# Summing the residual and the recurrence by an accumulating transfer ahead of the turn on TensorE

**Profile.** How to read it: one execution, slowest core, us unless ns; L and a number is a source line. 1 busy time by engine, 2 the same in 40 slices (tenths; PEclk the granted TensorE clock), 3 DMA queues, 4 the chain that set the end, 5 groups by cost and what they waited for, 6 DMA issues and landing times.

```text
span 1137.2 us, 19013 instructions
## 1 busy us (share of the span) xinstructions
PE 1041.6 (92%) x6408; PEld 756.7 (67%) x6408; DVE 1031.3 (91%) x1978; ACT 969.8 (85%) x1479; POOL 540.1 (47%) x276
## 2 busy tenths in 40 slices
PE   5989999999999999999999999999999999996554
PEld 3656677667767776777766766777677766774443
DVE  2537999999999999999999999999999999999974
ACT  3388998999999998999999999999999899987532
POOL 0113455545554564546455554555455554554341
PEclk9799999999999999999999999999999999987777
DMA  2100010110201110110111101020111011110111
GB/s 45 51 6 27 18 60 20 34 59 23 68 22 61 35 55 24 32 63 19 59 35 60 35 28 51 28 67 18 61 34 61 21 33 35 35 34 18 34 35 51
DMA packets 49260, 44.17 MB, mean 39 GB/s; under 512 B 3465, under 2 KB 49164, under 8 KB 49164
## 3 DMA queue, kind: packets, MB, share of 16 engines
q1 hardware_dynamic: 49164, 42.95, 12.0%
HBM read 12.27 MB, written 30.67 MB: 38 GB/s over the span
## 4 chain that ended last, share of the span: by engine, by line
PE 56%; ACT 28%; issue 10%; DVE 4%; DMA 1%; POOL 0%; SPq 0%; ACTq 0%; POOLq 0%; DVEq 0%
PE work L446 14%; PE work L435 11%; PE hbank L411 8%; PE hbank L380 7%; PE work L460 5%; PE work L457 4%; ACT centred L604 4%; ACT L586 3%; ACT out_sb L623 3%; ACT quant_t L611 3%; ACT resid L556 2%; ACT ga L596 2%; PE hbank L404 2%; ACT ga L579 2%; ACT L596 2%
## 5 line engine op out<-in xcount | busy, mean ns | idle before, releaser
L1025 POOL TENSOR_TENSOR rstd<-var_eps,minus_half 117x4 f32<-117x4 f32 x64 | 121.5, 1899 | 340.4 <-DVE var_eps L853 340.4
L446 PE MATMUL work<-normed,gate_w 128*128 128x468 f32 x512 | 248.4, 590 | 19.3 <-ACT gx L579 12.7
L435 PE MATMUL work<-frames_t,w_centred 128*128 128x468 f32 x512 | 234.9, 582 | 1.0 <-ACT frames_t L546 0.7
L1031 POOL TENSOR_TENSOR scaled<-centred,factor 117x1024 f32<-117x1024 f32 x64 | 173.2, 2706 | 84.3 <-DVE factor L883 84.3
L1018 POOL TENSOR_TENSOR ratio<-cum 128x936 f32<-128x936 f32 x64 | 150.6, 2353 | 70.0 <-DVE cum L801 70.0
L457 PEld LDWEIGHTS work<-w_mean,frames_t 128*117 128x117 f32 x1024 | 138.3, 184 | 62.8 <-issue 61.5
L411 PE MATMUL hbank<-f_hi,quant_t 128*117 128x256 f32 x512 | 146.4, 319 | 14.7 <-ACT quant_t L611 14.1
L460 PE MATMUL work<-inv_d_col,squares 128*117 128x1 f32 x1024 | 142.1, 243 | 0.0
L623 ACT ACTIVATE out_sb<-hbank,mean_out 117x256 f32<-117x256 f32 x256 | 109.4, 491 | 37.8 <-PE hbank L411 37.8
L411 PE MATMUL hbank<-f_lo,quant_t 128*117 128x256 f32 x512 | 136.1, 299 | 0.0
L411 PEld LDWEIGHTS hbank<-f_hi,quant_t 128*117 128x117 f32 x512 | 100.9, 197 | 51.3 <-ACT quant_t L611 51.3
(11 more groups left out here) (116 smaller groups left out, 2214.1 us busy)
## 6 DMA issues: line engine op xcount, KB each, us to landing
out_dram<-out_sb SPq DMA_DIRECT2D x64, 468.0 KB
raw<-x_dram SPq DMA_DIRECT2D x15, 708.0 KB
raw<-x_dram SPq DMA_DIRECT2D x4, 177.0 KB
ratio<-L_tok_W_dram SPq DMA_DIRECT2D x1, 256.0 KB, 2.8
rec<-L_ffn_weight_dram SPq DMA_DIRECT2D x1, 256.0 KB
gate_w<-L_attn_ig_w_dram SPq DMA_DIRECT2D x8, 4.0 KB, 1.9
gate_w<-L_attn_ag_w_dram SPq DMA_DIRECT2D x8, 4.0 KB, 1.7
ident<-ident_dram SPq DMA_DIRECT2D x1, 64.0 KB, 2.2
```

Of the source, the lines that this page charges most:

```text
L435: last = mm(o[:, 0:UNIT], w_centred[:, k, m * P:(m + 1) * P], frames_t[:, q % 2, :, 2 * k:2 * k + UNIT // 2], start=(k == 0), stop=(k == 1))
L446: mm(o[:, 0:UNIT], gate_w[:, g, k, :], normed[:, row.parity, k, u * UNIT:(u + 1) * UNIT], start=True, stop=True).then_inc(signal, 1)
L1025: g.tensor_tensor(rstd2[:, :], var_eps[:, :], minus_half[0:TILE, :], ALU.pow).then_inc(rstd2_done, 1)
L1031: g.tensor_tensor(scaled.rearrange("p t (b c) -> p (t b) c", c=BW), centred.rearrange("p t (b c) -> p (t b) c", c=BW), factor[:, :].unsque ...
```

**Old kernel.**

| | before |
|---|---|
| median of the runs | 1138.39 us |
| the profiled execution's own time | 1138.95 us |
| its span in the trace | 1137.2 us |
| TensorE matmul (PE) busy | 1041.6 us (92%) |
| VectorE (DVE) busy | 1031.3 us (91%) |
| ScalarE (ACT) busy | 969.8 us (85%) |
| GpSimd (POOL) busy | 540.1 us (47%) |
| mean share of the 16 DMA engines, data queue | 12.0% |
| chain that ended last: PE, ACT, issue, DVE | 56%, 28%, 10%, 4% |

**Reference program.**

```python
def reference(x, ...):
    h = _L0_tok_ref(x, W, b)                 # frames of 256, hop 64, window, @ W + b
    h = h + _L0_attn_ref(_layernorm(h), ...) # residual + recurrence
    h = h + _L0_ffn_ref(_layernorm(h), ...)  # residual + x_q @ w_q^T + bias
    return h

# _rglru, the recurrence, over time t:
#   a = exp(-8 * sigmoid(gate_a) * softplus(a_param))
#   p = cumprod(a), p_prefix = max(shifted p, 1e-7)
#   h = p_prefix * cumsum(x * sigmoid(gate_x) * sqrt(max(1 - a*a, 1e-7)) / p_prefix)
# _L0_ffn_ref: blocks of 32 channels, each scaled by a power of two from its largest
# magnitude, rounded to 4-bit values, scaled back, then the matrix product
```

**Modification.** The residual and the recurrence are added before the turn: once both halves of a unit of the recurrence are done, GpSimd issues a transfer from `rec` onto `resid` (both in SBUF) that adds, and `turn_h2` waits for it and turns `resid` alone. `resid` becomes a ring of ten units (before: two rows, eight units). The orders of all engines' streams and of the rotating PSUM banks are new: the loop body runs over single units (steps 16 to 65) with another order and other lags, and ahead of it and behind it stand written-out orders. The arithmetic instructions of DVE, ACT and POOL are the same ones as before, and their sizes too.

```diff
+HELD = 10
-        resid = sb("resid", [P, 2, HALVES, FRAMES])
+        resid = sb("resid", [P, HELD, HALVES, UNIT])
...
             def turn_h2(row, q, half):
                 n = row.v * UNITS + q
-                pe.wait_ge(rec_done, (n + 1) * HALVES)
+                pe.wait_ge(h2_added[n % 2], 16 * (n // 2 + 1))
 
                 wait(pe, out_done, (n - 2) * TILES + 2 * half + 2)
                 for t in (2 * half, 2 * half + 1):
-                    at = q * UNIT + t * TILE
-                    for source in (resid[:, row.parity], rec):
-                        for k in range(HALVES):
-
-                            first = source is not rec and t % 2 == 0 and k == 0
-                            last = mm(hbank[0:TILE, 2 * (q % 2) + half, (t % 2) * D + k * P:(t % 2) * D + (k + 1) * P],
-                                      source[:, k, at:at + TILE],
-                                      ident[:, :], is_transpose=True, start=first, stop=False,
-                                      skip_group_check=True)
+                    for k in range(HALVES):
+
+                        last = mm(hbank[0:TILE, 2 * (q % 2) + half, (t % 2) * D + k * P:(t % 2) * D + (k + 1) * P],
+                                  resid[:, n % HELD, k, t * TILE:(t + 1) * TILE], ident[:, :], is_transpose=True,
+                                  start=(t % 2 == 0 and k == 0), stop=False, skip_group_check=True)
                 last.then_inc(h2_turned, 1)
...
             def residual(row, q, m):
...
                 if m == 0:
-                    wait(act, h2_turned, ((row.v - 2) * UNITS + q + 1) * 2)
+                    wait(act, h2_turned, (row.v * UNITS + q - HELD + 1) * 2)
...
             def recurrence(row, u, k):
...
-                wait(dve, h2_turned, (n - UNITS + 1) * 2)
+                if n >= UNITS:
+                    dve.wait_ge(h2_added[n % 2], 16 * ((n - UNITS) // 2 + 1))
...
+            def residual_added(row, u):
+                n = row.v * UNITS + u
+                pool.wait_ge(rec_done, (n + 1) * HALVES)
+                g.dma_start(resid[:, n % HELD, :, :], rec[:, :, u * UNIT:(u + 1) * UNIT],
+                            accum_op=ALU.add).then_inc(h2_added[n % 2], 16)
...
+            def body(s):                       # GpSimd's stream; the other engines' alike
+                q, at = s % UNITS, spot(s)
+                if q == 2:
+                    at(11, difference)
+                elif q == 3:
+                    at(11, difference)
+                at(8, rstd1_of)
+                at(16, scale_down)
+                at(14, residual_added)
+                at(15, rstd2_of)
+                if q == 0:
+                    at(10, difference)
+                elif q == 3:
+                    at(15, move_means)
+                    at(10, difference)
```

More of the change, by code:

```diff
@@ L63 @@
 TINY = 1e-28
-def behind(q, lag):
-    return -((q - lag) // 4), (q - lag) % 4
+OPEN, CLOSE = 16, 66
 RING = [
-    ("proj0", 2, 2, 0), ("quant", 1, 4, 1), ("proj1", 2, 2, 2), ("audio", 3, 2, 0), ("rstd", 1, 2, 1),
[6 rows of a table removed]
-    ("proj0", 1, 1, 0), ("quant", 0, 3, 1), ("proj1", 1, 1, 2), ("audio", 2, 1, 0), ("rstd", 0, 1, 1),
-    ("gate1", 3, 2, 2), ("gate0", 3, 2, 0), ("gate2", 3, 2, 1), ("gate3", 2, 2, 2),
+    [
+        ("gate0", 9), ("gate1", 8), ("proj0", 5), ("quant", 15), ("proj1", 5), ("audio", 4), ("rstd", 6),
+        ("gate2", 7),
+    ],
+    [
+        ("gate2", 9), ("proj0", 5), ("quant", 15), ("proj1", 5), ("audio", 4), ("rstd", 6), ("gate1", 7),
+        ("gate3", 8), ("gate3", 6),
+    ],
+    [
+        ("gate0", 9), ("gate2", 8), ("gate0", 8), ("proj0", 5), ("quant", 15), ("proj1", 5), ("audio", 4),
+        ("rstd", 6),
+    ],
+    [
+        ("gate3", 9), ("gate2", 8), ("gate1", 8), ("proj0", 5), ("quant", 15), ("proj1", 5), ("audio", 4),
+        ("rstd", 6), ("gate3", 7), ("gate1", 6), ("gate0", 7),
+    ],
+]
+OPENING_FILLS = [
[11 rows of a table added]
+]
+CLOSING_FILLS = [
[3 rows of a table added]
+    ("quant", 53), ("proj1", 63), ("rstd", 62), ("gate2", 61, 60), ("quant", 54), ("rstd", 63), ("gate1", 62),
+    ("gate3", 61, 63), ("gate0", 61), ("gate2", 62), ("gate0", 62), ("quant", 55), ("gate3", 62),
+    ("gate2", 63), ("gate1", 63), ("quant", 56), ("gate0", 63), ("quant", 57, 58, 59, 60, 61, 62, 63),
 ]
@@ L93, in back, with fills, bank_of @@
         return Row(self.v - n)
[L96 to L101, removed]
-def bank_use(row, what, n):
[L106 to L113, removed]
+def fills():
+    order = [(what, n) for what, *units in OPENING_FILLS for n in units]
+    for s in range(OPEN, CLOSE):
+        order += [(what, s - lag) for what, lag in RING[s % UNITS]]
+    order += [(what, n) for what, *units in CLOSING_FILLS for n in units]
+    return {fill: (i % ROTATING, i // ROTATING + 1) for i, fill in enumerate(order)}
+FILLS = fills()
+def bank_of(row, what, n):
+    return FILLS[what, row.v * UNITS + n][0]
+def bank_use(row, what, n):
+    return FILLS[what, row.v * UNITS + n][1]
 def program(nc, x, tok_w, tok_b, a_param, ig_w, ig_b, ag_w, ag_b, ffn_w, ffn_b, delta_w, delta_act,
@@ L259, in program, with steps, on, spot @@
         N_CONSTS = 7
[L260 to L274, removed]
+        def steps(opening, body, closing):
+            opening()
+            for s in range(OPEN, CLOSE):
+                body(s)
+            closing()
+        def on(task, n, *parts):
+            row, u = Row(n // UNITS), n % UNITS
+            if not parts:
+                task(row, u)
+            for part in parts:
+                task(row, u, *(part if isinstance(part, tuple) else (part,)))
+        def spot(s):
             def at(lag, task, *which):
-                place = unit(step, q, lag)
-                if place:
-                    task(*place, *which)
+                n = s - lag
+                if 0 <= n < BATCH * UNITS:
+                    task(Row(n // UNITS), n % UNITS, *which)
             return at
@@ L287, in wait_taken @@
         def wait_taken(eng, row, what, n):
-            wait(eng, taken[bank_of(what, n)], bank_use(row, what, n))
+            wait(eng, taken[bank_of(row, what, n)], bank_use(row, what, n))
         def wait_full(eng, row, what, n):
-            wait(eng, full[bank_of(what, n)], bank_use(row, what, n))
+            wait(eng, full[bank_of(row, what, n)], bank_use(row, what, n))
         @block.sync
@@ L331, in store, with opening, closing @@
                 sp.dma_start(rows, out_sb[:, u % 2, :, :]).then_inc(stored[u % 2], 16)
[L333 to L340, removed]
+            def opening():
+                on(load, 0); on(load, 4); on(load, 8); on(load, 12); on(store, 0); on(store, 1); on(store, 2)
+                on(store, 3)
+            def body(s):
+                q, at = s % UNITS, spot(s)
+                if q == 0:
+                    at(0, load)
+                at(12, store)
+            def closing():
+                on(store, 54); on(store, 55); on(store, 56); on(store, 57); on(store, 58); on(store, 59)
+                on(store, 60); on(store, 61); on(store, 62); on(store, 63)
+            steps(opening, body, closing)
             for parity in range(2):
@@ L473, in spread_rstd @@
                 last.then_inc(signal, 1)
[L475 to L521, removed]
@@ L523, in _, with opening @@
-            steps(body)
+            def opening():
+                on(audio, 0); on(project, 0, 0, 1); on(audio, 1); on(stats, 0, 0, 1, 2); on(project, 1, 0)
+                on(stats, 0, 3); on(project, 1, 1); on(audio, 2); on(spread_rstd, 0); on(stats, 1, 0, 1, 2)
+                on(project, 2, 0); on(stats, 1, 3); on(project, 2, 1); on(audio, 3); on(spread_rstd, 1)
+                on(gate, 0, 3); on(stats, 2, 0); on(gate, 1, 1); on(stats, 2, 1); on(gate, 0, 0, 1); on(stats, 2, 2)
+                on(project, 3, 0); on(stats, 2, 3); on(project, 3, 1); on(audio, 4); on(spread_rstd, 2)
+                on(stats, 3, 0); on(gate, 1, 2); on(stats, 3, 1)
+                turn_ffn_weights()
+                on(gate, 0, 2); on(stats, 3, 2); on(project, 4, 0); on(stats, 3, 3); on(project, 4, 1); on(audio, 5)
+                on(spread_rstd, 3); on(stats, 4, 0); on(gate, 2, 1); on(gate, 1, 3); on(gate, 3, 3); on(stats, 4, 1)
+                on(gate, 1, 0); on(gate, 2, 2, 0); on(stats, 4, 2); on(project, 5, 0); on(stats, 4, 3)
+                on(project, 5, 1); on(audio, 6); on(spread_rstd, 4); on(stats, 5, 0, 1); on(gate, 2, 3)
+                on(gate, 3, 2); on(stats, 5, 2); on(gate, 3, 1); on(project, 6, 0); on(stats, 5, 3)
+                on(project, 6, 1); on(audio, 7); on(spread_rstd, 5); on(gate, 4, 3); on(stats, 6, 0); on(gate, 5, 1)
+                on(stats, 6, 1); on(gate, 4, 0); on(gate, 3, 0); on(gate, 4, 1); on(stats, 6, 2); on(project, 7, 0)
+                on(stats, 6, 3); on(project, 7, 1); on(audio, 8); on(spread_rstd, 6); on(stats, 7, 0)
```

(236 more changed lines are left out.)

276 lines of the change are left out of this document (133 added, 143 removed), and 20 rows, old and new, of tables (CLOSING_FILLS, OPENING_FILLS, RING).

**Forecast.** The prediction took VectorE (DVE) to become the bound once TensorE was lightened: 1138.4 us less 17 in the steady state, zero for the ends, gave 1121 us, between 1104 and 1142 us 8 times in 10.

**Outcome.** New time over old: 1.062, so slower.

The changed kernel takes 1214.97 us (median of six runs, 1199.96 to 1223.12) against 1139.37 us before: 1.062 times as long, with a 95% interval of 1.059 to 1.066. This ratio leaves out the longest run of the changed kernel, 1223.12 us, which counts as a slow one; the two medians as they stand are 1.066 apart. The forecast was 1121 us. The profiled execution took 1199.96 us, with a span of 1198.1 us.

A forecast was written before the change was run, and what follows sets the result against it.

The forecast's parts named there:

- zero for the two together: At the ends: the one unit deeper pipeline and last transfer's latency, against what the written-out orders give back, net zero.
- VectorE would be the bound, at 62.9 us a signal: Steady state: VectorE keeps its instructions, so a signal can't go under 62.9 us, against 64.4 before.
- The saving on TensorE: Half of turn_h2's transposes gone: 0.88 us of a unit's 16.1; 1.2 us a signal, 17 us over 14 signals.
- The transfers have room: 64 transfers of 479 KB fit: POOL is busy 67.57 of 128.8 us, the DMA engines 0.13.
- The way to the other side: POOL's issuing delays reciprocal root and scaling; 0.6 us longer for each of 64 units gives 1177 us; slower overall: 0.16.
- VectorE's wait for the centred tile: Steady state: VectorE's wait for ScalarE's centred tile shrinks from 1.4 us a signal to a few tenths.

**Why the prediction was wrong.**

**The main cause of the 76 us is the new order of the engines' work, which the prediction priced at zero.** It took the orders into account only at the ends, with "zero for the two together", and let the steady state go by VectorE's busy time. With the new orders and the ring of ten alone, with no transfer and with both sources turned as before, the kernel takes 1213.1 us instead of 1139. In its trace and in the one of before this is 63.6 us more over 14 signals, 7.5 in the opening and 3.4 in the closing. Eight of the 14 signals take 68.5 us at the full clock instead of 64.6, and four take 71.7 us, with about 10 us of each at half clock. Busy times at the full clock don't tell it: ScalarE's and TensorE's hardly move (60.4 and 64.0 us a signal, 60.3 and 63.0 before). Each engine waits in turn for another, TensorE for the copied quant 3.1 us a signal where it was 0.3; no wait of 0.2 us or more for a place in the ring of ten stands among the waits of such a signal, so the orders, and not the ring, are taken for the cause.

**That VectorE would be the bound, at 62.9 us a signal, held only in part.** (The prediction read two signals as 128.8 us; from block maximum to block maximum they take 129.2, and VectorE's 62.9 us is 63.1. Nothing hangs on it.) In the changed kernel it does come near to it where the clock is full: busy for 65.1 of 66.1 us, but its own busy time is 2.0 us above that of before. In signals with much half clock TensorE is the fuller one, 70.4 of 73.2 us. And with TensorE at its full load the new orders hold the signal up above both: when the work that VectorE lost to GpSimd's hold (1.6 us a signal) was given back there, the signal stayed at 68.4 us. VectorE was busy for 63.4 us of these, so 5.0 us of its time were waits or the gaps between instructions.

**The saving on TensorE was put at 17 us and is worth nothing under the old orders.** The prediction held that 0.88 us a unit less on TensorE would pull in VectorE's wait for ScalarE. With the old orders and the residual turned alone the kernel takes 1143.3 us, 1.003 times the time before. An undisturbed signal gains 0.6 us instead of 1.2: VectorE's wait for ScalarE's centred tile shrinks only from 1.4 to 0.7 us. From 243 us on every second signal is 1.0 us longer than before the change, behind a stretch at half clock. The term that the sum lacked is TensorE's clock: before, it was 1.00 from 113 us until the last of the 14 signals, and with less to do for TensorE it fell in every second signal.

**Under the new orders the saving is real and given back.** At the full clock a signal of the changed kernel takes 66.1 us, with the residual turned twice 68.5: 2.4 us less. But over the 14 signals the profiled changed kernel averages 956.3 / 14 = 68.3 us, since its clock drops 20 times in them, and with the residual turned twice it is 68.4. The medians are 1215.0 and 1209.6 us. The 60.9 us between the profiled spans of before and after are then made up of 14 x 1.5 = 21 us of longer signals at the full clock, another 30 us in the same signals, put down to the half clock, and 9.8 us at the two ends. The Trainium skill, TensorE: Matmul & The Clock Gate, "What's actually happening", says that the gate goes by how busy the engine has lately been; the runs agree, as the same program with the transposes doubled keeps a mean clock of 0.959 instead of 0.908. The load is not all of it: with as many transposes and no transfer it was 0.943.

**What was right.** The transfers have room: under the new orders the time with them is 1209.6 us, without them 1213.1 us, at equal work for TensorE and the same 68.5 us a signal at the full clock. The way to the other side that the prediction named as the strongest, POOL's issuing in front of what VectorE waits for, did not lengthen the signal by anything that these two runs show (an issue took 1.24 us on POOL in the median, 5.4 us to landing). And VectorE's wait for the centred tile did shrink, from 1.4 us to 0.4 us a signal at the full clock in the changed kernel; but VectorE's own busy time rose by 2.0 us there, 1.66 of it in the one mask that met GpSimd's scaling.

What stays open: which of the many moves in the orders make up the 3.9 us. Tried with TensorE at its full load, moving the mask, two turns and the second half of the feed-forward changed nothing; moving ScalarE's copy ahead of the residual gave 0.9 us a signal, and ahead of the centred tile as well took that back. Whether it is rather the one unit more between front and back was not tried, nor was the transfer under the old orders.

**What to carry to other kernels.**

Where three engines are each over 93% busy, the order of their streams is a part of the kernel like any other: a change that redraws it must be priced by that, and the data path should be tried first with the order kept. Work taken from TensorE isn't gained if the engine is what others wait for only some of the time and its clock falls with the load; look for the clock at 1.00 before, and ask what keeps it there. Put short VectorE operations that could meet a long GpSimd operation ahead of the instruction that releases GpSimd; here this took VectorE's busy time from 1068.0 to 1045.2 us, though the kernel's time moved from 1215.0 to 1202.6 us only, with intervals that meet.

**What the runs showed of the hardware.**

- TensorE's granted clock fell to half without a long pause. In the changed kernel, between 580 and 745 us, no gap between matmuls was over 1.67 us, and yet the clock fell at 745 us. With the residual turned twice it fell once before 1012 us, with the gaps much the same (the longest 1.68 us).
- What a stretch at half clock costs: with the old orders and the residual turned alone a signal with 3.4 us of it just ahead took 65.6 us instead of 63.9; with the new orders and no transfer a signal with about 10 us of it took 71.7 us instead of 68.5.
- A 117x32 integer mask on VectorE took 1.83 us instead of 0.17 us when it met a GpSimd operation, and ended 0.04 us after that.
- An adding transfer of 479 KB within SBUF landed 5.4 us after its issue in the median (4.8 to 10.0) and took 1.2 to 1.6 us on GpSimd's queue in the changed kernel. 64 of them left ACT's and DVE's busy time in a signal as it was (60.44 and 65.05 us with, 60.45 and 65.06 us without).
